# First mixture of experts of a decoder: slots found by one-hot products, rows gathered by slot, outputs added in DRAM

**Trace summary.** One profiled execution on the slowest core, in us unless ns is written; L12 is line 12 of the kernel. 1 busy time (PEld: TensorE's weight loads), 2 busy tenths in 40 slices (PEclk: granted clock), 3 DMA queues, 4 the chain that ended last, 5 costly groups with the idle time before them and its releaser, 6 DMA issues.

```text
span 1946.3 us, 34215 instructions
## 1 busy us (share of the span) xinstructions
PE 1585.0 (81%) x12584; PEld 1127.2 (58%) x12584; DVE 1293.2 (66%) x2875; ACT 1056.3 (54%) x2176; POOL 680.3 (35%) x773
## 2 busy tenths in 40 slices
PE   6488852549998888879898989998889997978874
PEld 5244432438777555557677766665548983655542
DVE  2678750157777588468999857736873457458877
ACT  4488820127676467438888445534764442037755
POOL 2355525278888112235665613220000110001123
PEclk9699966869999799887887989977999998969995
DMA  2200011100000000000000100000000000000000
GB/s 90 104 12 12 6 64 37 41 21 2 1 1 1 1 2 2 4 33 1 1 1 1 53 1 2 2 1 11 2 2 1 1 9 1 1 17 2 2 1 22
DMA packets 10518, 27.69 MB, mean 14 GB/s; under 512 B 2209, under 2 KB 6759, under 8 KB 9457
## 3 DMA queue, kind: packets, MB, share of 16 engines
q1 hardware_dynamic: 8306, 23.40, 3.4%
q0 software_dynamic: 2048, 2.12, 0.4%
HBM read 22.33 MB, written 5.24 MB: 14 GB/s over the span
## 4 chain that ended last, share of the span: by engine, by line
PE 46%; DVE 21%; POOL 12%; issue 10%; ACT 9%; DMA 1%; SPq 0%; DVEq 0%; POOLq 0%; ACTq 0%
PE PS L1236 5%; PE PS L1296 4%; DVE negmax L2451 4%; POOL big L766 3%; PE PS L1510 3%; PE PS L1521 3%; DVE V L2973 3%; POOL big L754 3%; ACT big L1978 2%; ACT big L1956 2%; PE PS L1318 2%; POOL big L762 2%; PE PS L1292 2%; PE PS L1241 2%; PE PS L1310 2%
## 5 line engine op out<-in xcount | busy, mean ns | idle before, releaser
L1956 ACT ACTIVATE big<-PS 128x1024 f32<-128x1024 f32 (+1 forms) x256 | 248.4, 971 | 180.3 <-PE PS L1247 179.5
L2451 DVE TENSOR_REDUCE negmax<-PS 128x4 f32<-128x1024 f32 x192 | 235.0, 1224 | 82.7 <-PE PS L1236 81.4
L650 POOL TENSOR_TENSOR rstd<-veps,mhalf 128x2 f32<-128x2 f32 x80 | 57.6, 720 | 427.9 <-DVE veps L2339 427.3
L1236 PE MATMUL PS<-KS,QS 32*128 32x256 f32 (+1 forms) x1152 | 141.3, 332 | 52.8 <-DVE negmax L2451 38.4
L1236 PEld LDWEIGHTS PS<-KS,QS 32*128 32x128 f32 x1152 | 92.2, 198 | 134.4 <-DVE negmax L2451 90.4
L1247 PE MATMUL PS<-QS,KS 32*128 32x256 f32 (+1 forms) x1152 | 140.3, 332 | 1.2 <-ACT big L1956 1.2
L1296 PE MATMUL PS<-big,V 128*32 128x256 f32 (+1 forms) x2048 | 139.7, 393 | 0.7 <-ACT big L1956 0.4
L676 POOL TENSOR_TENSOR res<-resb,XB 128x256 f32<-128x256 f32 x24 | 17.4, 726 | 305.3 <-ACT resb L2042 305.3
L2470 DVE SCALAR_TENSOR_TENSOR QT<-PS,wint 128x1024 f32<-128x1024 f32 x64 | 77.4, 1220 | 33.6 <-PE PS L1189 33.6
L970 PE MATMUL PS<-OT,W 128*128 128x256 f32 x272 | 74.0, 394 | 26.2 <-ACT QT L1915 26.2
L1247 PEld LDWEIGHTS PS<-QS,KS 32*128 32x128 f32 x1152 | 89.5, 197 | 6.8 <-issue 5.2
(11 more groups left out here) (426 smaller groups left out, 4354.3 us busy)
## 6 DMA issues: line engine op xcount, KB each, us to landing
W<-in_wpack SPq DMA_DIRECT2D x1, 4180.0 KB, 12.5
W<-in_wpack SPq DMA_DIRECT2D x1, 2560.0 KB, 8.4
W<-in_wpack SPq DMA_DIRECT2D x1, 2449.5 KB, 9.2
masks<-in_mask SPq DMA_DIRECT2D x8, 256.0 KB, 2.8
W<-in_wpack SPq DMA_DIRECT2D x1, 1538.0 KB, 6.1
x_tok<-in_x SPq DMA_DIRECT2D x1, 1024.0 KB, 4.9
ctxT<-in_ctx SPq DMA_DIRECT2D x1, 1024.0 KB, 8.0
x_slots<-ctxT SPq DMA_DIRECT2D x1, 1024.0 KB, 4.1
```

The source lines that it names most:

```text
L1236: mm = nc.tensor.matmul(PS[:, MAXB[half], o], QS[r, bm % 2, tm, j * P:(j + 1) * P], KS[r, bm % 2, tm, k], start=not a.causal, stop=last)
L1956: nc.scalar.activation(PX[:, T % 2, 2 * p:2 * p + 2, 0:cols], PS[:, exp_banks(g)[0]:exp_banks(g)[0] + 2, 0:cols], ACT.Exp, scale=a.scale). ...
L2451: ins = nc.vector.tensor_reduce(negmax[:, h:h + 2, :].rearrange("p h j -> p (h j)"), banks.rearrange("p h (j k) -> p (h j) k", j=2), AX.X, ...
```

**Starting point.**

| | us |
|---|---|
| median of three executions | 1942.32 |
| lowest, highest | 1924.64, 1943.56 |
| the profiled execution, its span | 1948.23, 1946.3 |
| busy over the span: PE, DVE, ACT, POOL | 1585.0, 1293.2, 1056.3, 680.3 |
| 282 to 324 us: PE, DVE, POOL busy | 0.13, 8.79, 32.55 |
| 332 to 371.5 us: PE, DVE, POOL busy | 36.40, 5.95, 0.00 |
| 371.5 to 421 us: PE, DVE, POOL busy | 11.41, 19.70, 37.65 |

**Task.**

```python
logits = xf.astype(jnp.float32) @ Wg.astype(jnp.float32)
probs = jax.nn.softmax(logits, axis=-1)
vals, idx = jax.lax.top_k(probs, TOP_K)
w = vals / (jnp.sum(vals, axis=-1, keepdims=True) + 1e-09)
counts = jnp.zeros((E,), dtype=jnp.int32)
combine = jnp.zeros((b * s, E), dtype=jnp.float32)
for k in range(TOP_K):
    oh = jax.nn.one_hot(idx[:, k], E, dtype=jnp.int32)
    pos = jnp.cumsum(oh, axis=0) - 1 + counts[None, :]
    keep = (oh == 1) & (pos < CAPACITY)
    counts = counts + jnp.sum(keep.astype(jnp.int32), axis=0)
    combine = combine + w[:, k][:, None] * keep.astype(jnp.float32)
for e in range(E):
    h = jax.nn.gelu(xf @ W1[e] + b1[e])
    ye = h @ W2[e] + b2[e]
    out = out + combine[:, e][:, None].astype(xf.dtype) * ye
...
x = _layernorm(x + _L0_ffn_ref(x, ...), axis=-1)
```

**Patch.**

- Two DRAM tensors replace the old ones: `x_rows` (the tokens by row) and `sum_rows` (the same rows, then one spare row for each slot). SyncE writes each pair's rows to both when the stage before has normalised the pair.
- The logits of 14 of the 16 tiles are made in the last steps of the stage before.
- The counts of both choices are made in one pair of products. For each of the 32 (choice, tile) chunks VectorE makes a one-hot matrix of token by place in bf16, and TensorE multiplies it with tables of the tile and lane numbers: the result says which token stands in each slot. A second set of 32 products, with the weights split in three bf16 parts, gives each slot's weight.
- GpSimd gathers the rows of each expert by slot, straight to SBUF, four experts ahead of the outputs. VectorE scales each expert's output, and GpSimd adds it by an accumulating indirect DMA to the tokens' rows of `sum_rows`; each expert's adds wait for those of the one before.
- SyncE reads the sums back in two parts, and VectorE and GpSimd normalise them.
- A part of the weight array with number tables (193 columns) is loaded at the start.

```diff
...
+def rows_in(e):
+    return sem(f"L0f_in{e % 4}"), 32 * (e // 4 + 1)
 def hidden(e, c):
     return 4 * (e % 2) + c
-fetched = big[:, 4096:8192].rearrange("p (k t d) -> p k t d", k=2, t=NT)
-x_slots = nc.dram_tensor("x_slots", (E * CAPACITY, D), F32, kind="Internal").ap()
-y_slots = nc.dram_tensor("y_slots", (E * CAPACITY, D), F32, kind="Internal").ap()
+x_rows = nc.dram_tensor("x_rows", (B * S, D), F32, kind="Internal").ap()
+sum_rows = nc.dram_tensor("sum_rows", (B * S + E * CAPACITY, D), F32, kind="Internal").ap()
...
+hot = big[:, 2048:4096].bitcast(BF16).rearrange("p (c s) -> p c s", s=P)
+whose = big[:, 4096:4608].bitcast(BF16).rearrange("p (c k j) -> p c k j", k=2, j=16)
+shares_of = big[:, 4608:5376].bitcast(BF16).rearrange("p (c k j) -> p c k j", k=3, j=16)
+in_chunk = big[:, 5376:5632].bitcast(BF16).rearrange("p (c j) -> p c j", j=16)
+summed_in = big[:, 4096:6144].rearrange("p (t d) -> p t d", d=D)
...
-            sp.dma_start(x_slots.rearrange("(p t) d -> p (t d)", p=P), ctxT[:, :]).then_inc(sem("L0f_cleared"), 16)
+            sp.dma_start(sum_rows[B * S:B * S + E * CAPACITY, :].rearrange("(p t) d -> p (t d)", p=P), ctxT[:, :])\
+              .then_inc(sem("L0f_rows"), 16)
         if s == "L0f":
-            by_slot = x_slots.rearrange("(c p) d -> p c d", p=P)
...
             sp.dma_start(wint[:, :], wint_in).then_inc(sem("wint_loaded"), 16)
+            sp.wait_ge(sem("L0f_added"), 32 * E)
+            for k, (a, b) in enumerate(((0, 4), (4, NT))):
+                sp.dma_start(summed_in[:, a:b, :], by_lane[1][:, a:b, :])\
+                  .then_inc(sem(f"L0f_back{k}"), 16)
...
+            for b in range(B):
+                sp.wait_ge(*x_ready("L0f", b))
+                for rows in by_lane:
+                    sp.dma_start(rows[:, 2 * b:2 * b + 2, :], x_tok[:, 2 * b:2 * b + 2, :]).then_inc(sem("L0f_rows"), 16)
...
-        def fetch(i):
...
+        def gather(e):
+            if e >= 4:
+                pool.wait_ge(*rows_in(e - 4))
+            for c in (2 * e, 2 * e + 1):
+                nc.gpsimd.indirect_dma_start(big[:, c * P:(c + 1) * P], None, x_rows,
+                                             bass.IndirectOffsetOnAxis(slot_of[:, c:c + 1], 0),
+                                             bounds_check=B * S - 1, oob_is_err=False).then_inc(rows_in(e)[0], 16)
+        def add_rows(e):
+            pool.wait_ge(sem(f"{n}_copied"), y_copied(e))
+            if e:
+                pool.wait_ge(sem(f"{n}_added"), 32 * e)
+            for j in range(2):
+                nc.gpsimd.indirect_dma_start(sum_rows, bass.IndirectOffsetOnAxis(slot_of[:, 2 * e + j:2 * e + j + 1], 0),
+                                             slot_y(e)[:, j * P:(j + 1) * P], None, compute_op=ALU.add)\
+                  .then_inc(sem(f"{n}_added"), 16)
         later_consts()
-        pool.wait_ge(sem(f"{n}_stored"), 16 * E)
...
+        pool.wait_ge(sem(f"{n}_rows"), 16 + 32 * B)
+        pool.wait_ge(sem(f"{n}_placed"), 1)
+        for e in range(4):
+            gather(e)
+        for e in range(E):
+            add_rows(e)
+            if e + 4 < E:
+                gather(e + 4)
+        for i in range(B):
+            pool.wait_ge(sem("var"), before(n, "var") + i + 1)
+            nc.gpsimd.tensor_tensor(root_of[:, 2 * i:2 * i + 2], spread_of[:, 2 * i:2 * i + 2], mhalf[:, :], ALU.pow)\
+              .then_inc(sem("rstd"), 1)
...
+                if g == PAIRS * B + 6:
+                    logits(0, 4)
+                elif g == PAIRS * B + 8:
+                    logits(4, 8)
+                    logits(8, 12)
+                elif g == PAIRS * B + 9:
...
     def L0f():
         n = "L0f"
         logit_turns(2 * B - 2, 2 * B)
-        logits(0, 4)
-        logits(4, 8)
-        logits(8, 12)
-        logits(12, 14)
         logits(14, 16)
-        for k in range(2):
...
+        pe.wait_ge(sem(f"{n}_slots"), 1)
+        pe.wait_ge(consts, EARLY)
+        both_choices = ohb[:, :, :, :].rearrange("p k t e -> p (k t e)")
+        nc.tensor.matmul(PS[:, 0, 0:S], tri[:, :], both_choices, start=True, stop=True)
+        nc.tensor.matmul(PS[:, 1, 0:S], onesb[:, :], both_choices, start=True, stop=True)\
+          .then_inc(sem(f"{n}_counts"), 1)
+        for c in range(2 * NT):
+            if c % 8 == 0:
+                pe.wait_ge(sem(f"{n}_slots"), 3 + c // 8)
+            mm = nc.tensor.matmul(PS[:, 7, 0:32], hot[:, c, :], whose[:, c, :, :].rearrange("p k j -> p (k j)"),
+                                  start=c == 0, stop=c == 2 * NT - 1)
+        mm.then_inc(sem(f"{n}_counts"), 1)
+        def share_of_slots():
+            pe.wait_ge(sem(f"{n}_slots"), 7)
+            pe.wait_ge(sem(f"{n}_placed"), 1)
+            for c in range(2 * NT):
+                mm = nc.tensor.matmul(PS[:, 7, 0:48], hot[:, c, :], shares_of[:, c, :, :].rearrange("p k j -> p (k j)"),
+                                      start=c == 0, stop=c == 2 * NT - 1)
+            mm.then_inc(sem(f"{n}_counts"), 1)
         def turn_slots(e):
-            pe.wait_ge(sem(f"{n}_in{0 if e < 2 else 1}"), 16)
+            pe.wait_ge(*rows_in(e))
...
+            if e == 1:
+                pe.wait_ge(sem(f"{n}_slots"), 8)
...
+            if e == 0:
+                share_of_slots()
...
         def choose(k, of):
             ch.step(nc.vector.tensor_tensor(found, of, wide(rts[:, k, :]), ALU.is_equal))
             ch.step(nc.vector.tensor_tensor(found, found, w8, ALU.mult))
-            ch.step(nc.vector.tensor_reduce(row8[:, k, :], found, AX.X, ALU.max))
...
+            r8 = row8[:, k * NT:(k + 1) * NT]
+            ch.step(nc.vector.tensor_reduce(r8, found, AX.X, ALU.max))
+            return nc.vector.tensor_tensor(ohb[:, k, :, :], found, wide(r8), ALU.is_equal)
+        def for_chunks(t):
+            return t.unsqueeze(2).broadcast_to([P, 2 * NT, 16])
         line.did(nc.vector.memset(keep_on, 1.0))
         line.wait()
         line.did(nc.vector.memset(by_expert(keep_on)[:, :, 0:1], 0.0))
         dve.wait_ge(sem(f"{n}_lg_psum"), 6)
         ch.step(nc.vector.tensor_reduce(rts[:, 0, :], logits, AX.X, ALU.max))
-        choose(0, logits)
+        ch.did(choose(0, logits))
         nc.vector.tensor_tensor(rt[:, 0, :, :], logits, wide(rts[:, 0, :]), ALU.subtract)\
           .then_inc(sem("logits_shifted"), 1)
-        dve.wait_ge(sem(f"{n}_slots"), 1)
+        ch.wait()
         ch.step(nc.vector.scalar_tensor_tensor(rest, ohb[:, 0, :, :], -BIG, logits, ALU.mult, ALU.add))
         ch.step(nc.vector.tensor_reduce(rts[:, 1, :], rest, AX.X, ALU.max))
-        slots(0)
-        choose(1, rest)
+        choose(1, rest).then_inc(sem(f"{n}_slots"), 1)
         dve.wait_ge(sem("logits_exp"), {"L0f": 1, "L2f": 2}[n])
-        ch.did(nc.vector.tensor_scalar(full[:, :, 0], by_expert(pre)[:, :, NT - 1], float(CAPACITY), None, ALU.min))
         ch.step(nc.vector.tensor_reduce(rts[:, 0, :], prob, AX.X, ALU.add))
-        slots(1)
         ch.step(nc.vector.reciprocal(rts[:, 1, :], rts[:, 0, :]))
+        dve.wait_ge(sem(f"{n}_counts"), 1)
+        ch.step(nc.vector.tensor_copy(by_expert(cnt), PS[:, 1, 0:S].rearrange("p (c e) -> p e c", e=E)))
+        ch.step(nc.vector.tensor_tensor_scan(pre, keep_on, cnt, 0.0, ALU.mult, ALU.add))
+        ch.step(nc.vector.tensor_tensor(by_choice(pos), by_choice(PS[:, 0, 0:S]), pre.rearrange("p (e c) -> p c e", e=E),
+                                        ALU.add))
+        ch.step(nc.vector.tensor_tensor(pos, pos, ohb[:, :, :, :].rearrange("p k t e -> p (k t e)"), ALU.mult))
+        ch.step(nc.vector.tensor_reduce(place, by_choice(pos), AX.X, ALU.add))
+        ch.step(nc.vector.tensor_scalar(upper, place, float(P), None, ALU.is_gt))
+        ch.did(nc.vector.scalar_tensor_tensor(column, row8, 2.0, upper, ALU.mult, ALU.subtract))
+        ch.step(nc.vector.scalar_tensor_tensor(place, upper, -float(P), place, ALU.mult, ALU.add))
+        ch.step(nc.vector.tensor_tensor(in_chunk, for_chunks(column), route("column").unsqueeze(1).broadcast_to([P, 2 * NT, 16]), ALU.is_equal))
+        ch.did(nc.vector.tensor_tensor(whose[:, :, 0, :], in_chunk, for_chunks(route("tile")), ALU.mult))
+        nc.vector.tensor_scalar(whose[:, :, 1, :], in_chunk, route("lane"), None, ALU.mult).then_inc(sem(f"{n}_slots"), 1)
+        for c in range(2 * NT):
+            ins = nc.vector.tensor_scalar(hot[:, c, :], iota_b, place[:, c:c + 1], None, ALU.is_equal)
+            if c % 8 == 7:
+                if c == 7:
+                    ch.wait()
+                ins.then_inc(sem(f"{n}_slots"), 1)
         ch.step(nc.vector.tensor_tensor(prob, prob, wide(rts[:, 1, :]), ALU.mult))
         for k in range(2):
             ch.step(nc.vector.tensor_tensor(scaled, prob, ohb[:, k, :, :], ALU.mult))
             ch.step(nc.vector.tensor_reduce(rts[:, 2 + k, :], scaled, AX.X, ALU.add))
+        dve.wait_ge(sem(f"{n}_counts"), 2)
+        ch.did(nc.vector.tensor_scalar(slot_sum, PS[:, 7, 0:16], 0.0, None, ALU.is_equal))
```

(144 more changed lines are left out.)

18 lines of the change are left out of this document (removed).

**Effect.** Run time went down by 3.0%.

| | before | after |
|---|---|---|
| median, us | 1942.94 (1924.64 to 1947.38) | 1880.28 (1879.56 to 1890.83) |
| profiled execution: time, span, us | 1948.23, 1946.3 | 1880.75, 1879.0 |
| mean granted clock of TensorE over the span | 0.873 | 0.895 |

The medians are those of four executions each. The ratio is 0.9698, with a 95% interval of 0.9658 to 0.9737: 62.7 us less by the medians, and 51 to 66 us less by the interval.

A forecast was written before the change was run, and what follows sets the result against it. One serial chain, from the last normalised pair of the stage before to the first wide attention, was taken as the bound. Its end moves from 422 to 371 us, so 1942 - 51 = 1891 us, between 1868 and 1911.

The forecast's parts named there:

- The forecast of 51 us for the stage: First mixture-of-experts stage: its last root comes at 371 us instead of 422, 51 us less.
- The front: Logits to first expert: logits about 5 us less, slots' tokens known near 292, first expert near 297 instead of 326.5.
- The experts: Eight experts: 42.4 us as before plus some 4 us for 32 share products; last output scaled near 343.
- The adds: GpSimd's accumulating adds into DRAM: each waits for the landing of the one before; the last lands near 350 us.
- The rival: Serial adds: over 13 us a pair, not about 3, takes back 80 us, near 1965 us; over 1% slower 0.02.
- The end: After the last add: read-back some 3 us, then VectorE about 2 us for each of eight pairs, until 371.

**Why the prediction was right, and where its terms were off.**

**The main cause.** The change makes the first mixture-of-experts stage shorter by 52.8 us, from 155.2 to 102.4 us by the traces, and that is most of the 62.7 us between the medians. It removes serial issues of indirect DMAs by GpSimd from the chain that runs there: 32 scatters ahead of the experts, 32 fetches behind them. From the known slots to the first expert 5.5 us pass instead of 45.1, for 11.2 us more of routing; from the last output to the normalised tokens 26.0 us instead of 54.5. With only the scatters put back the stage took 129.8 us (the program 1917.5 us); with only the store, fetches and pairwise combine put back it took 124.1 us (1909.7 us). So without the adds in DRAM the change is worth 31.1 us of the stage, and without the gathers by slot 25.4 us. Both figures hold the logits made ahead, 5.6 us of the chain, and the one-hot products; no run took either of these away alone. With GpSimd paused in the shortened stage until it took 143.7 us, the program took 1924.4 us.

**The forecast of 51 us for the stage was right within 2 us, in part by luck: its terms partly cancelled.** The mechanism was the one forecast. The prediction let the stage end at 371 us where before it ended at 422 by the last root. It ended at 368.8. That the last output came when forecast (342.8 for 343 us) is luck: the first expert began 6.5 us earlier, and the experts took 5.9 us longer.

- The front: the prediction had the slots' tokens known near 292 and the first expert at 297 us. Measured: 285.0 and 290.5. Its own terms (logits 5 us shorter, 6 to 9 us for the one-hot compares, about 11 for the rest of the routing) end at 288 to 291 and not at 292. Beyond that, the stage's logits began 2.0 us earlier in this trace and took 0.6 us less, and the 32 compares took 5.20 us. The rest of the routing took 12.0 us, 1 us more than counted.
- The experts: forecast were 42.4 us as before plus 4 us for the products of the weights. Those 32 products took 0.97 us; no row of the kernel before had given the 4 us. But the experts took 52.3 us. TensorE waits 1.8 us for the rows of the second expert and 6.2 us in all for those of experts 4 to 7, whose gathers GpSimd issues between the adds. The prediction counted 5.2 us of issue for two adds and two gathers against 4.9 us for an expert, and put nothing on it. A round took 6.5 us, 1.6 us more than an expert, four times. The stage did not end later for it: with all gathers ahead of the adds TensorE's waits for rows fell from 15.4 to 9.3 us and the last output came at 336.9 instead of 342.8, but the first add was issued 3.9 us later, and the stage took 102.5 us.
- The adds: last landing near 350, measured 353.6. The add was priced like a plain indirect DMA, 1.29 us from one issue to the next; it takes 1.87 us (1.56 us and 0.30 of issue). In the last three experts, where no gather lies between, a pair takes 5.9 us: 1.87 us for the first, 3.2 to 3.4 us from the start of the second to its landing, and 0.7 us until the next starts. From the first add at 303.7 us to 353.6 GpSimd's issues and these landings follow each other.
- The rival, a pair of adds that takes over 13 us until it has landed, did not come: it took 5.2 us. Its price was also too high. By its own figures 80 us on 1891 are 1971 and not 1965 us, and the adds run beside the experts: eight pairs at 13 us from 303.7 would end near 408, 54 us after the measured landing, which by that estimate gives a time near 1934 us, still below the kernel before.
- The end: 2 us of VectorE for a pair were expected; the seven operations took 1.5 us, 12.0 us for eight pairs. With the last adds and the read-back of 2.8 us, that stands where 32 fetches stood.

On the wait itself the Trainium skill, "DMA: Bandwidth & Descriptors", in its rules for kernel authors, says that an accumulating DMA reads its destination and writes it later with nothing held in between, so that another access to the same bytes has to wait for its semaphore. The kernel after waits in that way; what no run here shows is the loss of a sum without the wait, which wasn't tried.

**What was missed.** The median fell by some 10 us more than the stage. That isn't clear of noise: the interval of the ratio leaves 51 to 66 us, and 52.8 lies in it. In the traces 1.7 us lie ahead of the stage, which a second pair of traces did not repeat (5.7 us the other way), and 12.8 us behind it, where no code was changed. The windows show the same work at another granted clock: the two stages directly behind took 396.2 us at 0.93 before and 389.4 at 0.96 after. A second trace of each kernel gave 1522.9 and 1508.8 us behind the stage, against 1523.0 and 1510.2, but the parts did not repeat: one later attention stage took 112.7 us in the first trace of the kernel before and 127.6 in the second. One trace speaks against the stage's length as the reason: with pauses that made the stage 41.3 us longer, the stretch behind still took 1508.6 us. Part of it may be chance: untouched, the kernel before varied between 1921.5 and 1949.1 us in 13 executions with a median of 1938.8, and both traced ones were above that median. Taking 1938.8 us for before leaves 58.5 us of gain, 6 us more than the stage. What was alike in all eight traces is that the two stages directly behind took 384.9 to 389.4 us in the six traces of kernels with the change or a part of it and 393.4 and 396.2 in the kernel before. So some 4 to 11 us there may be a lasting effect; what causes it stays open.

**What to carry to other kernels.**

Where a stage runs alone, count the indirect DMAs that one engine issues in series, at its time from one issue to the next: 1.29 us here for a plain one, 1.87 us for an accumulating one. A gather by destination lets the consumer start after its own two transfers (5.5 us from the known slots here), while a scatter by source makes it wait for all 32 (45.1 us). A chain of dependent adds in DRAM costs issue plus landing at every link, 5.9 us here for two DMAs. Once it is longer than the compute beside it (4.95 us an expert here), feeding the compute sooner gains nothing, as the run with all gathers ahead showed (102.5 us for the stage against 102.4).

**What the runs showed of the hardware that was not expected.**

**VectorE's operations take longer beside some of GpSimd's.** The constants that GpSimd makes lay behind the scatters before the change (the memset at 322.4 us); after it, with no scatters ahead of them, they come at the start of the stage. GpSimd's timeline of the kernel after:

```profile
263.53 1.79 POOL L662 MEMSET SEL<- 16x2048 f32 x1
...
268.37 0.63 POOL L669 TENSOR_SCALAR_AFFINE_SELECT causal<-causal 128x512 bf16<-128x512 bf16 x1
```

VectorE's timeline of the same stretch:

```profile
263.61 1.86 DVE L2397 TENSOR_SCALAR x_tok<-res,mv,rstd 128x128 f32<-128x128 f32 x2 [0.82 <-POOL rstd L677]
...
268.51 0.63 DVE L2777 TENSOR_TENSOR rt<-rt,W 128x128 f32<-128x128 f32 x1
```

The two operations that normalise the last pair took 1.86 us, ending with the memset; before the change the same two took 0.60 us. The multiply took 0.63 us beside GpSimd's select, where it took 0.29 us before. Both lie on the chain, some 1.6 us together, the first of them ahead of the stage's start. This repeats: 1.86 us and 0.62 to 0.63 us in all six traces of kernels with the constants there, 0.60 and 0.29 us in both traces of the kernel before. No run moved the constants alone. The Trainium skill, "SBUF — State Buffer", section on the two separate sides of SBUF, describes a port pair shared by these two engines, which one holds for a whole instruction while the other is blocked. The trace agrees: VectorE's operations start behind GpSimd's and end 0.15 us after the memset and 0.14 us after the select.

**An accumulating indirect DMA costs GpSimd more to issue**: 1.57 us against 0.97 to 1.04 us for plain ones of the same 128 rows of 512 bytes.
